# Attention and gated experts on eight cores: when the gate and up weights are loaded

**Profiler page.** How to read it: one execution, slowest core, us unless ns; L and a number is a source line. 1 busy time by engine, 2 the same in 40 slices (tenths; PEclk the granted TensorE clock), 3 DMA queues, 4 the chain that set the end, 5 groups by cost and what they waited for, 6 DMA issues and landing times.

```text
span 119.5 us, 4300 instructions; the slowest of 8 cores (114.0 to 119.5 us)
## 1 busy us (share of the span) xinstructions
PE 100.4 (84%) x1382; PEld 81.7 (68%) x1382; DVE 83.6 (70%) x235; ACT 67.7 (57%) x237; POOL 56.4 (47%) x77
## 2 busy tenths in 40 slices
PE   5988498969419999999998999997796899999920
PEld 5866377959305767777675677885694799999910
DVE  5185989779734632469685644797788779999962
ACT  4122367975821725199796341949534685866740
POOL 7120100101001069999970078699953756774810
PEclk9999999999975699999999999999999999999995
DMA  2877394369996429268444133743000000000101
GB/s 67 140 56 124 130 239 129 57 204 184 255 356 223 155 33 272 75 164 194 70 97 132 13 118 110 219 25 19 5 0 3 3 5 0 5 0 3 44 8 44
DMA packets 18054, 11.90 MB, mean 100 GB/s; under 512 B 11312, under 2 KB 16816, under 8 KB 17776
## 3 DMA queue, kind: packets, MB, share of 16 engines
q1 hardware_dynamic: 17312, 8.08, 30.9%
q0 software_dynamic: 720, 3.54, 9.5%
HBM read 8.76 MB, written 2.85 MB: 97 GB/s over the span
## 4 chain that ended last, share of the span: by engine, by line
PE 44%; DMA 23%; DVE 10%; issue 8%; SPq 6%; POOL 3%; ACT 2%; DVEq 1%; POOLq 1%; ACTq 0%
DMA q2rep<-qd 8%; DMA q_by_channel<-qs 6%; PE TB L766 6%; PE S L782 5%; DMA qd<-qs 4%; PE TB L802 3%; PE S L802 3%; SPq L484 3%; PE S L734 3%; PE S L743 3%; PE TB L652 2%; DMA yT<-y2d 2%; POOL quads L637 2%; DMA y2d<-z 2%; PE S L806 2%
## 5 line engine op out<-in xcount | busy, mean ns | idle before, releaser
L997 ACT ACTIVATE prob<-S,nmax 128x256 f32<-128x256 f32 (+15 forms) x64 | 23.5, 388 | 11.9 <-DVE nmax L1152 11.7
L637 POOL TENSOR_TENSOR quads<-qbd,quads 128x256 f16<-128x256 f32 x36 | 23.7, 672 | 11.5 <-ACT quads L1082 11.3
L603 POOL DMA_DIRECT2D w<-in_Wup x6 | 3.4, 566 | 36.3 <-DMA w<-in_Wup 32.0
L1082 ACT ACTIVATE quads<-qbd 128x256 f16<-128x256 f32 x36 | 14.9, 415 | 9.0 <-DVE qbd L1280 8.2
L1152 DVE TENSOR_REDUCE nmax<-S 128x2 f32<-128x512 f32 (+15 forms) x32 | 13.6, 434 | 8.5 <-PE S L748 8.4
L766 PE MATMUL TB<-ident,prob 128*128 128x128 f32 x96 | 15.7, 287 | 2.0 <-ACT prob L997 1.2
L997 ACT ACTIVATION_READ_ACCUMULATOR prob<-S,nmax 128x1 f32 x64 | 13.9, 218 | 0.0
L743 PE MATMUL S<-ekh,q 128*128 128x144 f16 (+8 forms) x64 | 10.4, 218 | 3.2 <-DVE q L1139 3.0
L766 PEld LDWEIGHTS TB<-ident,prob 128*128 128x128 f32 x96 | 10.4, 144 | 3.4 <-issue 3.3
L950 PE MATMUL S<-wdnh,quads 128*128 128x128 f16 x64 | 11.6, 219 | 1.0 <-ACT quads L1082 0.8
L926 PE MATMUL TB<-xTh,wuph 128*128 128x256 f16 x44 | 12.0, 272 | 0.1
(11 more groups left out here) (154 smaller groups left out, 277.9 us busy)
## 6 DMA issues: line engine op xcount, KB each, us to landing
w<-in_Wup POOLq DMA_DIRECT2D x6, 384.0 KB, 5.2
w<-in_Wdn POOLq DMA_DIRECT2D x3, 384.0 KB, 4.0
q2rep<-qd SPq DMA_DIRECT2D x1, 1024.0 KB, 9.2
evw<-in_evrows SPq DMA_DIRECT2D x1, 1024.0 KB, 11.9
y1d<-z SPq DMA_DIRECT2D x2, 512.0 KB, 4.3
y2d<-z SPq DMA_DIRECT2D x8, 128.0 KB, 2.3
q2rep<-qd SPq DMA_DIRECT2D x1, 512.0 KB, 4.7
quads<-q_by_channel SPq DMA_DIRECT2D x4, 64.0 KB, 4.1
```

The lines of the kernel that those rows point to most:

```text
L637: nc.gpsimd.tensor_tensor(hidl[n % KEPT][:, :], hid[n % HELD][:, :], hidh[n % KEPT][:, :], ALU.subtract).then_inc(lo_done, 1)
L997: last = nc.scalar.activation(prob[:, PB[g]:PB[g] + W2], bank(o, n)[:, 256 * a:256 * a + W2], ACT.Exp, bias=nmax[:, g:g + 1], accum_out=su ...
L1082: nc.scalar.activation(hidh[n % KEPT][:, :], hid[n % HELD][:, :], ACT.Copy).then_inc(hi_done, 1)
```

**Timings so far.**

| | before |
|---|---|
| time, median of 3 runs | 121.09 us (120.98 to 123.12) |
| time of the profiled execution | 121.05 us |
| its span, slowest core (7) | 119.5 us |
| spans of cores 0 to 7 | 114.0, 118.9, 117.2, 116.6, 114.7, 114.8, 117.9, 119.5 us |
| mean granted TensorE clock, cores 0 and 7 | 0.991 and 0.957 |
| busy on core 7: TensorE, VectorE, ScalarE, GpSimd | 84%, 70%, 57%, 47% |
| chain that ended last, share of TensorE and DMA | 44% and 23% |
| gate and up pieces: size, median from issue to landing | 384 KB, 5.2 us |
| value embeddings: size, issue to landing | 1,024 KB, 11.9 us |

**Computes.**

```python
# x: [16, 256, 128], 16 heads of 8 channels; all in float32
qkv = x @ Wattn + battn                       # q, k, v: [b, 16, 256, 8]
rel = jnp.tril(idx[:, None] - idx[None, :])
rk, rv = embk[rel], embv[rel]                 # [256, 256, 8]
att = einsum('bhtd,bhsd->bhts', q, k) / sqrt(8) + einsum('bhtd,tsd->bhts', q, rk)
att = softmax(where(causal, att, -inf))
y = einsum('bhts,bhsd->bhtd', att, v) + einsum('bhts,tsd->bhtd', att, rv)
x = layernorm(x + y @ Wproj + bproj)
# one shared and eight routed experts, I = 256
expert(x, Wg, Wu, Wd) = silu(x @ Wg.T) * (x @ Wu.T) @ Wd.T
probs = sigmoid(x @ Wr.T + rb)                # the two largest of 8 are the weights
out = expert(x, shared) + sum_e cw[e] * expert(x, Wg[e], Wu[e], Wd[e])
return layernorm(x + out)
```

**Patch.** Before, GpSimd issues all six gate and up pieces one behind the other from the landing of the second x on. After, it issues only piece 0 there. It then waits until the spread k, `q2rep` of sequence 1 and the value embeddings have landed, and issues pieces 1, 2 and 3. Pieces 4 and 5 are issued behind the splits of pieces 0 and 1. The first down piece is issued behind the split of piece 3, and the second and third behind the split of piece 5; before, they stood behind the splits of pieces 2, 4 and 5.

```diff
             pool.wait_ge(xT_in[1], 16)
-            for i in range(2 * THIRDS):
+            load_weights(0)
+            pool.wait_ge(k_spread_in, 4 * 16)
+            pool.wait_ge(q2rep_in[1], 16)
+            pool.wait_ge(ev_in, 16)
+            for i in range(1, 2 * THIRDS - 2):
                 load_weights(i)
             pool.wait_ge(bp_in, 16)
             residual(0)
             pool.wait_ge(q2_done, 2 + len(PIECES))
             for i in range(2 * THIRDS):
                 split_weights(i)
-                if i in (THIRDS - 1, 2 * THIRDS - 2):
-                    load_weights(2 * THIRDS + (i > THIRDS))
+                if i < 2:
+                    load_weights(2 * THIRDS - 2 + i)
+                if i == THIRDS:
+                    load_weights(2 * THIRDS)
                 if i == 2 * THIRDS - 2:
                     pool.wait_ge(router_in, 3 * 16)
...
+            load_weights(3 * THIRDS - 2)
             load_weights(3 * THIRDS - 1)
             pool.wait_ge(x1_done, 2)
             split_weights(2 * THIRDS)
```

**After the run.** Slower: a run takes 3.0% more time than it did.

The kernel became slower: 126.11 us median (124.42 to 128.57, 4 runs) against 121.03 us (120.26 to 123.12). The ratio is 1.030, with a 95% interval of 1.021 to 1.040. The ratio leaves out executions in which one die ran at a lower clock, so it is smaller than that of the two medians. The profiled execution took 125.67 us. Its cores spanned 123.6, 122.3, 119.5, 118.9, 124.1, 119.6, 118.0 and 118.6 us; core 4 is the slowest and is the one shown.

What follows compares the result with a forecast made beforehand. Up to about 35 us the slowest core was taken as bound by its transfers, later GpSimd as deciding. Of about 5 us won early, 1.5 to 2 stay: 121.1 minus 1.8 gives 119.3 us, range 116.3 to 122.2 us.

Steps and rivals of the forecast that it cites:

- The early gain: Before the experts: taking pieces 1 to 3 out of q's transfers wins 4 to 6 us on TensorE at 49 us.
- The first transfer: Early stretch: q going to DRAM, 7.45 us before the change, was to get an estimated 2 us shorter.
- the second: Early stretch: q coming back spread from DRAM, 9.17 us before the change, was to get 1 to 2 us shorter.
- The 3 us for the low clock: TensorE's 14.70 us at granted clock 0.79: about 3 us won if the low clock goes with the idle time.
- The splits start near 44 us, no earlier than before: GpSimd: embeddings land near 33.5 us, pieces 1 to 3 go out at about 33.5, 38 and 43 us, then splits start.
- the last split end near 64 us: GpSimd's gate and up splits, with waits for pieces 4 and 5 between: end near 64 instead of 61.6 us.
- The last two down pieces, one behind the other, let the down splits begin at about 70 us: GpSimd: down splits begin at about 70 us, before at 69.29 us; the change spends its 6.67 us of slack.
- The low halves and the normalisation then come at most 1 to 2 us earlier: GpSimd behind the down splits: normalisation, before at 82.79 us, 1 to 2 us earlier at most; VectorE's buffers hold TensorE until then.
- the 1.8 us kept in the sum: Whole kernel: of about 5 us won early some 1.5 to 2 stay, so 121.1 minus 1.8 is 119.3 us.
- The prediction's way to the other side: TensorE's idling before the experts lowers its clock, GpSimd comes 2 us later: 123 us; slower by over 2% had chance 0.12.

**Why the prediction was wrong.**

The main cause of the slowdown: GpSimd comes late to the down splits. (A split makes the two float16 halves of a weight piece with a cast and a subtraction.) Holding gate and up pieces 1 to 3 back until the value embeddings had landed made the last gate and up split end 7.2 us later (68.8 instead of 61.6 us on the slowest cores), which used up the 6.7 us for which GpSimd had idled in front of the down splits. A wait of 3.8 us for a down piece then came on top. The down splits started 4.3 us late (73.6 instead of 69.3 us), the normalisation of sequence 1 3.1 us late, and TensorE, which waits for that normalisation, lost its full clock and with it 1.5 us more: together the 4.6 us between the slowest cores. Two runs bear this out. The kernel before with 4.6 us of extra GpSimd work in front of the down splits, and nothing else, took 125.2 us against 121.6 us, a ratio of 1.030, which is that of the changed kernel. The changed kernel with its three new waits taken out (for the spread k, `q2rep` and the value embeddings) took 122.7 us, 1.0% above the kernel before: the waits bring about two thirds of the loss. What the new places of the later pieces cost beyond that stays open.

There is a second effect. The splits now run beside VectorE's norm of sequence 0 and hold it up: 7.1 us instead of 4.6 us. That such an overlap can cost by itself was shown by the kernel before with the same extra work put into GpSimd's idle time, where GpSimd is late for nothing: 126.4 us against 121.6 us. But that run was harsher than the change, since its extra instructions came without waits between; with waits it took 123.2 us against 122.3 us, which its interval does not tell from no change, though the norm was 1.0 us longer in the median. In the changed kernel the norm ends 2.3 to 3.5 us before the down splits start, on every core, so the first effect sets their start and the second lies mostly inside it. The second shows once the first is mended: with the last down piece issued one split later, the down splits start right behind the norm, and the norm ends 1.4 us later than in the kernel before.

Point by point:

- The prediction had 119.3 us, faster, within 116.3 to 122.2 us; the measured time is 126.1 us, slower. It failed in its sign.
- The early gain (4 to 6 us for TensorE at 49 us, from taking pieces 1 to 3 out of the way of the transfers of q) was right in kind and far too large. The first transfer (`q_by_channel`, which `q2rep` does not read but follows in SyncE's order) gave 1.9 us where 2 us were said, the second 0.7 us where 1 to 2 us were said. The 3 us for the low clock did not come on the slowest core: 0.84 granted for 0.79. Some cores did keep the full clock from 32 to 42 us, five of eight where it was two, but the slowest sets the time. In the median of the cores the residual addition starts 1.1 us earlier (60.9 for 61.9 us). A kernel without pieces 1 to 5 at all won only 1.7 us at that place and 1.7 to 2.7 us in all (119.6 against 122.3 us by the medians), so nothing here shows that 5 us were to be had from these transfers.
- "The splits start near 44 us, no earlier than before" failed on the slowest core. It took the embeddings to land near 33.5 us; there the wait for them ended at 36.96 us, and the splits started at 47.55 us. It then had the last split end near 64 us; even from its own start that was tight, since the splits before took 61.6 - 43.8 = 17.8 us without any wait in them. It ended at 68.8 us. In the median of the cores the forecast was good (33.8 us for the embeddings, 43.9 us for the splits), but there the splits before had started at 42.3 us: what came out for the middling core was set beside the start on the slowest.
- "The last two down pieces, one behind the other, let the down splits begin at about 70 us" named a real cost, 3.8 us of waiting for a piece that the next instruction does not need. The down splits began at 73.6 us on the slowest core. In the median they did begin at 70.0 us, but there they had begun at 66.8 us before. Issuing the last piece one split later brought the time from 126.1 to 124.5 us, on different chips and with a wide interval.
- "The low halves and the normalisation then come at most 1 to 2 us earlier" is the step on which the forecast failed. The normalisation came 3.1 us later on the slowest core, 2.1 us in the median. The step did not follow from the prediction's own numbers either: with the down splits at 70 us for 69.29 us, GpSimd, which idled for only 1.10 us between them and the normalisation, could have been at most 0.4 us earlier. The rest of the 1.8 us kept in the sum had no source. It was right that these, and not the early transfers, decide the time.
- That GpSimd's splits slow VectorE's norm was not in the prediction at all. The rows of before could have pointed to it: there the norm fell into GpSimd's idle time.
- The prediction's way to the other side, TensorE idling until its clock falls and GpSimd coming 2 us later, with 123 us, is what happened, only in another place (before the projection of sequence 1, not before the experts) and larger: 3.1 us from GpSimd and 1.5 us from the clock. It was told, but it was held for unlikely, with a chance of 0.12.

**What to carry to other kernels.**

Idle time of an engine off the critical path is a budget. Before a load is held back, add up its landing, every wait that it puts into the consumer and the time of the consumer's own work, on the slowest core, and compare the sum with that idle time. Look also at what runs on VectorE in the stretch into which GpSimd's work would slide. A wait that stands in front of work which does not need it, like the issue of the third down piece here, costs all of its length once the slack is gone; with the three new waits taken out the same 3.4 us fell into idle time and cost nothing.

**What the runs showed of the hardware.**

- While GpSimd runs a cast, a subtraction or an addition from SBUF, some VectorE instructions on SBUF operands are held until it ends: 0.16 us became 1.44 us, on two elements a partition, and the two held ones at 66.17 and 67.36 us end within 0.01 us of the GpSimd instruction that ran. Not all are held. The two batch statistics took 0.49 us together beside GpSimd's subtraction in the changed kernel (at 63.88 us) and 0.49 us with GpSimd idle in the kernel before (at 65.02 us); the reciprocal behind them took 0.34 us in both. The Trainium skill, page "SBUF — State Buffer", section "Who interferes with whom", names the cause: VectorE shares a pair of SBUF ports with GpSimd, whichever issues first keeps it for its whole instruction, and a VectorE instruction with at most one SBUF input, outside the modes that use both ports, does not contend. The rows of this case agree where they can: the held instructions ended with GpSimd's, and the statistics and the reciprocal, with one input, were not held. An operation with a scalar and one input (65.35 us, 0.72 for 0.17 us) was held too; that it ran in one of those modes no row shows.
- VectorE was not let in between two GpSimd instructions that follow each other without a wait: one addition took 4.76 us through four of them. With a semaphore wait between them, a gap of 0.13 to 0.15 us, the longest hold in the rows of the norm was 1.42 us.
- From the start of the second normalisation to the end, every core with the full clock between 84 and 94 us needed 36.7 to 36.9 us in every kernel profiled here. Cores with a mean granted clock of 0.83 to 0.95 there needed 37.2 to 38.2 us. So the lower clock cost 0.5 to 1.5 us on top of the wait in front of it. In 37 of the 64 core traces TensorE had waited 1.6 to 2.0 us for that normalisation, and the clock fell in none of them; in the other 27 it had waited 2.0 to 3.1 us, and the clock fell in 18. It stayed full behind a wait of 2.72 us and fell behind one of 1.99 us, so the length of the wait alone did not decide it.
